# Relu-squared attention in a four-layer kernel: pair 3 squared by ScalarE, and four moves in the order of a sequence's work

## The edit

ScalarE squares pairs 1 and 3 instead of 1 and 5, and VectorE pairs 0, 4, 5, 6 and 7. TensorE turns the first half's factor (turn_factor) at the end of slot 2 instead of slot 1, and spreads it (spread_factor) behind slot 3's aggregation instead of ahead of it; ScalarE copies the turned factor behind the squares of the values. The third and fourth value projections swap their banks. ScalarE makes the high parts of q and k in slot 4, ahead of the tanh of gate unit 2, instead of in slot 5. GpSimd scales the values in four instructions instead of one.

```diff
--- before.py
+++ after.py
@@ -344,7 +344,7 @@
         G_BANK = (0, 0, 1, 1)
         FT_BANK = (1, 0)
         F_BANK = ((1, 0), (0, 0))
-        SQUARED_BY = ("dve", "act", "pool", "dve", "dve", "act", "dve", "dve")
+        SQUARED_BY = ("dve", "act", "pool", "act", "dve", "dve", "dve", "dve")
         SQUARE_DONE = {"dve": "attn_made", "act": "attn_made_act", "pool": "attn_made_pool"}
 
         def squared(q, g):
@@ -684,7 +684,9 @@
                         hold(s["inv_made"], front.n)
                         hold(s["v_copied"], 4 * front.n)
                         vv = v[front.p][:].rearrange("q j (h d) -> q (j h) d", d=DV)
-                        pool.tensor_tensor(vv, vv, inv3[:, 4 * HEADS:].unsqueeze(2).to_broadcast([P, 2 * HEADS, DV]), ALU.mult).then_inc(s["v_made"], 1)
+                        for part in range(4):
+                            some = vv[:, HALF * part:HALF * part + HALF, :]
+                            pool.tensor_tensor(some, some, inv3[:, 4 * HEADS + HALF * part:4 * HEADS + HALF * part + HALF].unsqueeze(2).to_broadcast([P, HALF, DV]), ALU.mult).then_inc(s["v_made"], 1)
                     if fetch and g == 5:
                         hold(s["var3"], fetch.n)
                         n = chain.step(pool.tensor_scalar(veps3[:], meanvar3[:, :, 1], 1.0, LN_EPS, ALU.mult, ALU.add))
@@ -935,22 +937,22 @@
                     if tail and g == 1:
                         take_aggregate(tail, 1)
                     if tail and g == 2:
-                        take_factor(tail, 0)
                         square_aggregate(tail, 1)
                     if front and g == 2:
                         for h in range(2):
                             act.wait_ge(s["v_copied"], 4 * (front.n - 1) + h + 3)
                             square_of(front, 4 + h, v[front.p][:, 1, 512 * h:512 * h + 512])
+                    if tail and g == 2:
+                        take_factor(tail, 0)
                     if front and g == 3:
                         unit_tanh(front, 0)
                         unit_tanh(front, 1)
                     if front and g == 4:
                         gate_tanh(front, 0)
-                        unit_tanh(front, 2)
-                    if front and g == 5:
                         wait(act, s["terms_ps"], 4 * (front.n - 1))
                         act.wait_ge(s["qk_scaled"], front.n)
                         act.activation(terms[:, :, :, 0, :].rearrange("q j h d -> q (j h) d"), qk[:].rearrange("q j h d -> q (j h) d"), ACT.Copy).then_inc(s["high_made"], 1)
+                        unit_tanh(front, 2)
                     if tail and g == 5:
                         tanh_of_norm(tail, 1)
                     if att and g == 5:
@@ -1174,7 +1176,7 @@
                 if g % 4 == 0:
                     wait(pe, s["aggr_out"], 2 * (q.n - 1) + g // 4)
                 if g == 0:
-                    pe.wait_ge(s["v_made"], q.n)
+                    pe.wait_ge(s["v_made"], 4 * q.n)
                 pe.wait_ge(*squared(q, g))
                 for c in range(2):
                     for h in range(2):
@@ -1252,9 +1254,7 @@
                     if front and g == 0:
                         project_qk(front, 0)
                     if front and g == 2:
-                        project_v(front, 2, 0)
-                    if tail and g == 3:
-                        spread_factor(tail, 0, 0)
+                        project_v(front, 2, 1)
                     if end and g == 4:
                         b = fill(0, [(s["x3_made"], end.n)], [(s["o_made"], 2 * end.n)])
                         for j in range(2):
@@ -1271,6 +1271,8 @@
                         aggregate(tail, 6 + g)
                     if att and g >= 2:
                         aggregate(att, g - 2)
+                    if tail and g == 3:
+                        spread_factor(tail, 0, 0)
                     if front and g == 0:
                         project_qk(front, 1)
                     if end and g == 0:
@@ -1278,10 +1280,10 @@
                     if front and g == 1:
                         project_v(front, 0, 1)
                         project_v(front, 1, 0)
-                    if tail and g == 1:
+                    if front and g == 2:
+                        project_v(front, 3, 0)
+                    if tail and g == 2:
                         turn_factor(tail, 0)
-                    if front and g == 2:
-                        project_v(front, 3, 1)
                     if front and 2 <= g <= 5:
                         project_gate(front, g - 2)
                     if tail and g == 3:
@@ -1791,9 +1793,9 @@
                         take_v(front, 1, 0)
                         qk_sum(front, 1)
                     if front and g == 2:
-                        take_v(front, 2, 0)
+                        take_v(front, 2, 1)
                         v_sum(front, 0)
-                        take_v(front, 3, 1)
+                        take_v(front, 3, 0)
                         v_sum(front, 1)
                     if front and g == 3:
                         silu_unit(front, 0)
```

## What the kernel has to compute

```python
x = x + rwkv_attention(layernorm(x))          # L0 attention
x = x + moe_top4_of_32(layernorm(x))          # L0 FFN
x = x + relu2_attention(layernorm(x))         # L1 attention: the stage of the change
x = x + transformer_block_with_moe(...)       # L1 FFN
...
def _L1_attn_ref(tokens, Wqg, Wkv, Wout):      # 16 heads, keys 16 wide, values 64 wide
    qg = split_heads(tokens @ Wqg, HEADS)
    kv = split_heads(tokens @ Wkv, HEADS)
    queries, gates = (qg[..., :DIM_KEYS], qg[..., DIM_KEYS:])
    keys, values = (kv[..., :DIM_KEYS], kv[..., DIM_KEYS:])
    queries, keys, values = (l2norm(queries), l2norm(keys), l2norm(values))
    sim = jnp.einsum('bhid,bhjd->bhij', queries, keys)
    attn = jnp.square(jax.nn.relu(sim))
    aggr = jnp.einsum('bhij,bhjd->bhid', attn, values)
    out = tanh_norm(aggr) * jnp.tanh(jax.nn.silu(gates))
    ...
    return out @ Wout
```

## Where the time went without the edit

| what | value |
|---|---|
| time before, median of 3 (lowest to highest) | 1825.94 us (1817.69 to 1830.04) |
| the profiled execution, its span | 1818.18 us, 1816.5 us |
| PE busy | 1267.4 us (70%) |
| DVE (VectorE) busy | 1097.8 us (60%) |
| POOL (GpSimd) busy | 898.0 us (49%) |
| ACT (ScalarE) busy | 756.0 us (42%) |
| first value projection (L1192) of two sequences in a row | at 741.51 us and at 789.32 us |

### One profiled run, no edit

The page is one execution under the profiler, slowest core; times in us unless marked ns, Lnnn a source line. Parts: engine busy times, 40 slices in busy tenths (PEclk is TensorE's granted clock), DMA queues, the critical chain, the costliest instruction groups (busy, mean ns, idle before and its releaser), DMA issues. The chain is left out here.

```text
span 1816.5 us, 26759 instructions
## 1 busy us (share of the span) xinstructions
PE 1267.4 (70%) x8186; PEld 758.0 (42%) x8187; DVE 1097.8 (60%) x2712; ACT 756.0 (42%) x1237; POOL 898.0 (49%) x1119
## 2 busy tenths in 40 slices
PE   3434431536788888888788888558887888848885
PEld 1222221313355555555454455423443443426774
DVE  6787870156666666666566753157787777743222
ACT  1101100315555555555455555026666666622221
POOL 2355666543566666656566635432332333226554
PEclk8555555668788888878888977659999998978787
DMA  4000002600000000000000000120000000001110
GB/s 133 26 17 26 14 14 38 134 15 5 1 8 9 8 7 8 7 8 7 3 7 7 7 4 7 49 68 10 18 13 17 18 19 16 13 14 48 42 40 11
DMA packets 73600, 41.61 MB, mean 23 GB/s; under 512 B 23979, under 2 KB 68908, under 8 KB 73476
## 3 DMA queue, kind: packets, MB, share of 16 engines
q1 hardware_dynamic: 53044, 28.36, 5.7%
q0 software_dynamic: 20432, 11.70, 3.1%
HBM read 31.16 MB, written 23.87 MB: 30 GB/s over the span
## 5 line engine op out<-in xcount | busy, mean ns | idle before, releaser
L1873 DVE TENSOR_REDUCE terms<-psum 128x4 bf16<-128x1024 f32 x128 | 157.0, 1226 | 41.9 <-PE psum L1364 34.1
L1182 PE MATMUL psum<-attn,v 128*64 128x256 f32 x1024 | 164.9, 450 | 1.6 <-ACT aggT L899 1.6
L875 ACT ACTIVATE attn<-psum 128x1024 f32<-128x1024 f32 x128 | 130.5, 1019 | 83.8 <-PE psum L1169 83.5
L639 POOL TENSOR_TENSOR o_inv<-o_norm,minus_half 128x16 f32<-128x16 f32 x32 | 93.3, 2915 | 137.0 <-DVE o_norm L1698 137.0
L630 POOL DMA_INDIRECT yg<-ye_dram,routel x128 | 131.4, 1027 | 44.9 <-issue 39.2
L982 ACT ACTIVATE prob<-psum 128x512 f32<-128x512 f32 x256 | 138.6, 596 | 35.0 <-PE psum L1328 34.4
L583 POOL DMA_INDIRECT xe_dram<-rows_out,route x128 | 131.9, 1030 | 39.7 <-issue 39.0
L722 POOL TENSOR_SCALAR veps<-meanvar 128x2 f32<-128x2 f32 x32 | 6.1, 191 | 278.9 <-DVE meanvar L1851 277.8
L1341 PE MATMUL psum<-prob,v 128*32 128x256 f32 x1024 | 141.8, 400 | 0.7 <-ACT pvT L987 0.4
L1198 PE MATMUL psum<-x3T,w_g 128*128 128x256 f32 x256 | 76.9, 427 | 35.0 <-DVE silu_g L1712 31.9
L1693 DVE TENSOR_TENSOR attn<-psum,attn 128x1024 f32<-128x1024 f32 x80 | 97.1, 1214 | 6.0 <-ACT attn L875 3.1
(11 more groups left out here) (307 smaller groups left out, 3027.3 us busy)
## 6 DMA issues: line engine op xcount, KB each, us to landing
x4n_dram<-x4n SPq DMA_DIRECT2D x16, 256.0 KB
w<-in_w POOLq DMA_DIRECT2D x48, 64.0 KB, 2.3
x_in<-in_x SPq DMA_DIRECT2D x8, 256.0 KB, 2.7
xe_dram<-zero_rows SPq DMA_DIRECT2D x8, 256.0 KB, 3.0
x_dram<-x1s SPq DMA_DIRECT2D x8, 256.0 KB, 2.4
xe_dram<-rows_out,route POOLq DMA_INDIRECT x128, 2.1
xe<-xe_dram SPq DMA_DIRECT2D x16, 128.0 KB, 2.5
ye_dram<-ye SPq DMA_DIRECT2D x16, 128.0 KB, 2.1
```

The costliest lines, as they stand in the source:

```text
L639: n = chain.step(pool.tensor_tensor(o_inv[:], o_norm[:], minus_half[:].rearrange("q (j h) -> q j h", j=2), ALU.pow))
L875: act.activation(r[:], psum[:, 2 * (g % 2):2 * (g % 2) + 2, :], ACT.Relu).then_inc(s["relu_made"], 1)
L1182: mm = pe.matmul(bank[4 + g % 4 // 2][DV * h:DV * h + DV, g % 2 * SEQ:(g % 2 + 1) * SEQ], v[q.p][:, c, head * DV:(head + 1) * DV], attn[g ...
L1873: dve.tensor_reduce(heads[:, :, jp, :], psum[:, 4:6, :].rearrange("q a (b k) -> q a b k", b=2), AX, ALU.max, negate=True).then_inc(s["max_ ...
```

## On the chip

Slower: a run takes 0.83% more time than it did.

| kernel | median (lowest to highest) | executions | ratio to before (95% interval) |
|---|---|---|---|
| before | 1829.59 us (1812.74 to 1845.0) | 12 | |
| changed | 1841.11 us (1835.32 to 1853.65) | 12 | 1.0083 (1.0056 to 1.011) |

What follows compares the result with a forecast made beforehand. No engine was taken as full; the last hand-over in each slot set the time. 0.7 + 1.06 - 0.46 = +1.3 us a sequence, +18 us over 14 full ones, about 1 us for partial ones: 1845 us, range 1815 to 1857.

Steps and rivals of the forecast that it cites:

- the place was foreseen: Slot 3: ScalarE's 1.06 us square of pair 3, between relu and tanh, lands whole on TensorE's order, delaying everything behind.
- None is full: the end of a slot is set by the last hand-over: Attention stage, about 48 us a sequence: engines hand over work in fixed order, so the forecast follows the slots.
- the bank swap: Slot 2: gate unit 0 shares bank 0, waits for VectorE's 0.69 us copy, starts near 749.4: about +0.7 us.
- the removed 1.67 us wait for the factor would turn into another: Slot 2: the factor wait goes, but aggregation still needs ScalarE's copy, so it starts only about 0.4 us earlier.
- The high parts are made ahead, so VectorE's split no longer waits 0.46 us: Slots 4 and 5: early high parts end the wait of VectorE's split, taking 0.46 us off each sequence.
- Pair 3's square leaves VectorE where it next waits anyway: Slots 4 and 5: taking pair 3's square off VectorE was counted as nothing, as was giving it pair 5's.
- The sum of the terms, times 14: Whole kernel: 0.7 + 1.06 - 0.46 = +1.3 us a sequence, +18 us over 14 full ones.

## Looking back

### Why the predicted number was right, and the way to it was not

The prediction was 1845 us with 1815 to 1857 us as its range, slower by 19 us. Measured were 1841.11 us and 0.83% (10 to 20 us). Below, a step is the time from one sequence's first value projection to the next one's, in the one profiled execution of each kernel, and "at half clock" is time in which TensorE's granted clock was 0.50 (1.2 GHz) and not 1.00 (2.4 GHz).

**The main cause: the place was foreseen, the way it costs was not.** ScalarE squares pair 3 between the relu of that pair and the tanh of gate unit 0, and TensorE already waited for that tanh's silu. With the square given back to VectorE the changed kernel took 1803.57 us, 2.5% less (0.9834 against 1.0083 of before), and with the square left on ScalarE but put behind the tanh 1818.22 us, 2.0% less. So in this kernel the place of the square costs the time, and more than all that was lost. The Trainium skill, "TensorE: Matmul & The Clock Gate", section "Architectural detail: the array is 16× 32×32, not 1× 128×128", says that ScalarE's and VectorE's queues are strictly first in, first out. The traces agree for ScalarE: the tanh started at 767.63 us, behind the 1.06 us square issued ahead of it, though its matmuls, started at 764.12 us, took 1.13 us.

TensorE's wait for the silu grew from 1.19 to 2.15 us, as foreseen. But TensorE is not idle for longer in all: 8.19 us of a step before, 7.94 us after. What grew is the time that its matmuls take, from 38.45 to 39.90 us of a step, with a mean granted clock of 0.83 and 0.81. The same holds against the changed kernel with the square undone: of the 3.33 us between the steps (47.84 and 44.51 us) 3.12 us are busy time (39.90 and 36.78 us, at 0.81 and 0.87) and 0.21 us idle time. The square's place makes the kernel slow by way of TensorE's clock.

**"None is full: the end of a slot is set by the last hand-over": the step that failed.** In slot 4, with the sum of squares and the output projection, TensorE waits for nobody (in one step of the changed kernel no idle time over 0.2 us from 769.05 to 784.25 us), and its own speed sets the end. With the square ahead of the tanh, gate unit 1 starts 1.09 us later than with it undone (12.54 and 11.45 us into the step), but gate unit 2, behind the output projection, 2.69 us later (23.55 and 20.86 us, medians). The other 1.60 us are the same matmuls with 6.8 us instead of 3.4 us at half clock.

**The terms up to the turned q and k: a right sum of wrong terms.** I put 0.7 us on the bank swap, 1.06 us on the square, and took off 0.46 us for the early high parts: 1.3 us for a step. The turned terms came 1.31 us later (30.06 against 28.75 us). But the parts measured otherwise. With all of the change but the square, gate unit 1 comes 0.39 us later than before, and the turned terms 0.34 us earlier, so that between the two 0.73 us are won, not 0.46; with the square on top the terms come 1.65 us later, not 1.06: 0.39 less 0.73 plus 1.65 is 1.31 us. The bank swap was too dear because the fourth value projection is ahead by what the removed wait gave. That the removed 1.67 us wait for the factor would turn into another was right: TensorE waits 1.31 us for ScalarE's copy of the aggregate in its place.

**"The high parts are made ahead, so VectorE's split no longer waits 0.46 us": sized from one step, and with two causes.** Over the 14 steps of before the wait averaged 1.05 us; the 0.46 us came from one of the two shortest. ScalarE made the high parts behind pair 5's square, and the change takes away both reasons for the wait. Either is enough: with the squares moved alone no such wait is left, and with the high parts moved and pair 5's square still on ScalarE none is left either. The gain counts once. With the square, the factor and the banks moved, the terms are turned at 30.05 us; with the high parts moved as well, at 30.06 us.

**"Pair 3's square leaves VectorE where it next waits anyway": counted as nothing.** Before, TensorE's scores in slot 5 waited for that square in 12 of the 14 steps, 1.2 to 3.0 us in most and 30.2 us in all, but not in the step that I had read. That wait and the factor's are gone in the changed kernel; they are why TensorE's idle time did not grow. On the start of the terms it tells little, as expected: with pair 3's square on ScalarE behind the tanh the terms come at 28.23 us, with it on VectorE at 28.41 us.

**"The sum of the terms, times 14": right by luck.** It takes TensorE's clock as given. It isn't:

- The square alone, on the kernel before, makes gate unit 1 1.09 us later and costs nothing (ratio 0.9984, 0.9949 to 1.0018), where my term would have made 0.8%.
- All the rest of the change without the square, which I had put at 0.7 less 0.46 us or +3 us in all, gains 1.66% (0.9834, 0.977 to 0.9897), or 30 us.
- Square and rest together cost 0.83%. Added up, the two would have given a gain of 1.8%; 2.6% (give or take 0.8%) come from their meeting.

The lengths of the steps follow: 46.64 us before, 46.17 with the square alone, 44.51 with the rest alone, 47.84 with both, of which 16.0, 15.0, 11.4 and 17.8 us passed at half clock. At half clock matmuls take longer: in one step of the changed kernel the sixteen matmuls of a sum of squares took 3.41 us at 0.50 and 1.95 us at 1.00. And inside the kernel before, two steps with the terms turned at 28.7 us are 43.67 and 48.50 us long, with TensorE busy for 37.53 and 41.42 us and 10 and 20 us at half clock.

**What stays open.** That the steps differ in half clock is shown; what picks one pattern or another is not. Between before and the changed kernel the split into idle and busy time rests on one profiled execution of each; the kernel-wide clock of all executions does not tell them apart (median 0.776 for both), while the changed kernel (0.770 to 0.782) at most touches those with the square undone (0.782 to 0.797) or behind the tanh (0.787 to 0.795). Nor is it shown which part works against the square. With the high parts and the scaling beside it the ratio is 1.005 (1.0014 to 1.0087), with the factor and banks beside it 1.0024 (0.9991 to 1.0057), which favours the first pair and does not settle it. Which of the early high parts and the four-part scaling brings the 1.4% between the factor and banks alone (0.9979) and all the rest (0.9834) wasn't tried; the early high parts are the likelier, as they end the split's wait (0.75 us a step there) and bring the terms from 29.51 to 28.41 us.

### What to carry to other kernels

Before work moves to a less busy engine, look at what stands behind it in that engine's order: a 1.06 us square behind the tanh left the next gate unit where it was, and one instruction earlier it made it 1.09 us later, where TensorE waits for the next result. When a wait goes away, find out all that made it: two moves that each end the same wait gain it once. Read a wait over all steps, and not from one. Where the granted clock moves within a step, terms from the timeline add up to where a result is ready, but not to the time of the kernel: compare TensorE's busy and idle time over many steps, and run the parts alone and together.

### What the runs showed of the hardware

TensorE's clock can fall while it is busy. After a wait of 1.06 us that ended at 978.16 us, the changed kernel with pair 3's square given back to VectorE has these windows (us, then busy time with count of PE, PEld, DVE, ACT and POOL, the granted TensorE clock, DMA share, GB/s):

```profile
976.50:978.50 2.00, 0.94 (x8) 0.42 (x5) 1.08 (x2) 0.82 (x2) 1.68 (x3) 1.00 0.01 1
978.50:980.50 2.00, 2.00 (x18) 1.92 (x16) 1.87 (x4) 0.60 (x1) 1.84 (x2) 1.00 0.01 0
980.50:982.50 2.00, 2.00 (x13) 1.57 (x13) 1.79 (x8) 0.85 (x1) 1.51 (x2) 0.56 0.01 1
982.50:984.50 2.00, 2.00 (x13) 2.00 (x12) 1.79 (x7) 1.12 (x2) 0.00 (x0) 0.59 0.01 2
984.50:986.50 2.00, 2.00 (x19) 1.92 (x18) 1.97 (x6) 0.96 (x1) 0.79 (x1) 1.00 0.00 0
```

Here some 3.4 us pass at a granted clock of 0.50 (twice 0.44 plus 0.41, times 2), and in the changed kernel, after a wait of 2.15 us, some 6.8 us. In the trace of before, with one and the same order of work, both lengths occur after waits of 1.19 and 1.20 us, so the length of the wait alone does not decide. The Trainium skill, "TensorE: Matmul & The Clock Gate", section "Part 1: The HAM clock gate (the "warmup" mystery)", says that the clock has two levels, 1.2 and 2.4 GHz, and follows how busy TensorE has been. The levels agree with the windows, 0.50 and 1.00; the fall comes some 2.6 us behind the end of this wait (1.5 us in the changed kernel), with TensorE fully busy. Over the 14 steps the granted clock goes from 0.81 in the changed kernel to 0.87 with the square undone, with 558.66 and 514.92 us of TensorE's busy time for the same matmuls.
